# A four-layer graph network on one core: L2's tables made in three phases, table rows stored a step later, filler rows spread, one joint product, one-hots per tile

### What is the reference?

```
L0: relu/norm of x @ W_self.T + b, plus the same of segment_sum(w * x[src], dst) @ W_neigh.T + b
L1: twice: agg = segment_sum(x[src], dst); h = bn(relu((x + agg) @ W1 + b1)); leaky(bn(h @ W2 + b2))
L2: h = concat(x[row], x[col], edge_attr) @ W + b      # W is 384 x 128, row = src, col = dst
    msg = relu(layernorm(h) * gamma + beta);  out = segment_sum(msg, row)
L3: h = x @ kernel; score = exp(clip(leaky([h[t], h[s]] @ attention)));
    out = segment_sum(alpha * h[s], t), alpha = score / sum of scores of the target
```

### What does the change do?

1. Filler spread: `fill_a` gets the index p*33 + j in its column for the other node, `fill_b` the two parts of j*128 + p, by three iotas on GpSimd. SyncE and GpSimd wait for all 7 fill operations.
2. L2's node stage (kind 2) gets steps of its own, `tables`, in `node_pe` and `node_act`. y is transposed into banks 4 and 5 (`y_bank`), xnew into banks 6 and 7 (`turned_bank`), the products always go to banks 0 to 3. At step s TensorE transposes xnew of s-2, then y of s, then multiplies s-2.
3. Joint product: P and Q of a block come from one product of 256 columns. The bias is laid down ahead of it by a product of `ones_h` with `bias2`, a bf16 tile with the bias split over its first rows, for two blocks at a time. `b2c` is now loaded to all partitions, and eight VectorE operations at the start make `bias2`.
4. Table rows stored later: SyncE stores the table rows of s-3, not s-2, at step s, for kinds 2 and 3. `run_steps` writes out as many first steps as that needs.
5. One-hots per tile: in L2's edge stage four VectorE instructions of 128x128 in place of one of 128x512.

```diff
         FILL_A, FILL_B, QUARTER = 33, 22, P // 4
         fill_a = take((FILL_A, EROW))
+        fill_i = fill_a.bitcast(I32)
...
         def run_steps(eng, steps, unroll, lag, step):
-            for s in range(unroll):
-                step(s, s, 0)
-            with eng.Fori(1, steps // unroll) as i:
+            first = max(1, -(-lag // unroll))
+            for s in range(first * unroll):
+                step(s, s % unroll, s // unroll)
+            with eng.Fori(first, steps // unroll) as i:
...
+        y_bank = ps[:, 4:6, :].rearrange("p a b -> p (a b)")[:, 0:BSTEP * D]
+        turned_bank = ps[:, 6:8, :].rearrange("p a b -> p (a b)")[:, 0:BSTEP * D]
...
-                    if kind != 4:
-                        sp.wait_ge(n.pev, g + (n.done + 1))
...
-            run_steps(sp, NSTEPS, 2, 2, step)
+                g, (kk, _) = s - 3, back(k, u, 3, 2)
+                if kind != 4 and live(g, NSTEPS):
+                    sp.wait_ge(n.pev, g + (n.done + 1))
...
+                    sp.dma_start(blocks_of(tab, g), row).then_inc(n.tab[kk], 16)
+            run_steps(sp, NSTEPS, 2, 3, step)
...
+            pool.iota(fill_i[:, :, D + 1], pattern=[[1, FILL_A]], base=0, channel_multiplier=FILL_A).then_inc(s_fillsrc, 1)
+            pool.iota(fill_b[:, :, H3 + 1], pattern=[[1, FILL_B]], base=0, channel_multiplier=0, allow_small_or_imprecise_dtypes=True).then_inc(s_fillsrc, 1)
+            pool.iota(fill_b[:, :, H3 + 2], pattern=[[0, FILL_B]], base=0, channel_multiplier=1, allow_small_or_imprecise_dtypes=True).then_inc(s_fillsrc, 1)
...
+                def tables(s, k, u):
+                    g, (kk, gu) = s - 2, back(k, u, 2, 2)
+                    if live(g, NSTEPS):
+                        act.wait_ge(n.ptr, g + (n.done + 1))
+                        act.activation(proj_t[:, kk], turned_bank, ACT.Copy).then_inc(n.ptrc, 1)
+                    if live(s, NSTEPS):
+                        root(s)
+                    if live(g, NSTEPS):
+                        wait(act, n.tab[kk], gu * 16 + n.half)
+                        act.wait_ge(n.pmm, g + (n.done + 1))
...
-                            if kind == 2:
-                                at = j * 2 * D
-                                pe.matmul(res[:, at:at + D], lhsT=feat, rhs=wc[:, 0, :], start=True, stop=False)
-                                pe.matmul(res[:, at:at + D], lhsT=ones[0:1, :], rhs=b2c[:, :], start=False, stop=True)
-                                m = pe.matmul(res[:, at + D:at + 2 * D], lhsT=feat, rhs=wc[:, 1, :], start=True, stop=True)
...
+                def tables(s, k, u):
+                    g = s - 2
+                    if live(g, NSTEPS):
+                        pe.wait_ge(n.xnew, g + (n.done + 1))
+                        wait(pe, n.ptrc, g + n.done)
+                        for j in range(BSTEP):
+                            m = pe.transpose(turned_bank[:, j * D:(j + 1) * D], xnew[:, k, j], ident[:, :])
+                        m.then_inc(n.ptr, 1)
+                    if live(s, NSTEPS):
+                        wait(pe, n.ch, (s - 1) * 9 + 1 if s else 0)
+                        for j in range(BSTEP):
+                            m = pe.transpose(y_bank[:, j * D:(j + 1) * D], y_all[:, bass.ds(s * (BSTEP * P) + j * P, P)], ident[:, :])
+                        m.then_inc(n.tr, 1)
+                    if live(g, NSTEPS):
+                        pe.wait_ge(n.ptrc, g + (n.done + 1))
+                        wait(pe, n.pev, g + n.done)
...
+                            if j % 2 == 0:
+                                w = min(2, BSTEP - j)
+                                pe.matmul(res[:, at:at + w * 2 * D].rearrange("p (b f) -> p b f", f=2 * D)[:, :, 0:D], lhsT=ones_h[:, :],
+                                          rhs=bias2[:, :].unsqueeze(1).to_broadcast([P, w, D]), start=True, stop=False, skip_group_check=True)
+                            m = pe.matmul(res[:, at:at + 2 * D], lhsT=proj_t[:, k, j * D:(j + 1) * D], rhs=wc_flat[:, 0:2 * D], start=False, stop=True, skip_group_check=True)
...
-                    plain_onehot(p, kk, pst[:, kk, :, 0:1], onehot)
+                    for j in range(G):
+                        ins = dve.tensor_scalar(onehot[:, kk % 4, j], iota[:, :], pst[:, kk, j, 0:1], None, ALU.is_equal)
+                    ins.then_inc(p.oh, 1)
```

More of the change, by code:

```diff
@@ L751, in _ @@
             pool.wait_ge(ranks.ranked, 1)
[L752 removed]
+            pool.wait_ge(s_fillsrc, 7)
             pool.wait_ge(s_fill, FILLED)
@@ L1261, in step @@
                     g, (kk, gu) = s - 1, back(k, u, 1, 2)
-                    front = bank_slot(k)
-                    if live(s, NSTEPS) and kind == 2:
-                        wait(pe, n.pev, s + (n.done - 1))
-                        for j in range(BSTEP):
-                            m = pe.transpose(front[:, j * D:(j + 1) * D], y_all[:, bass.ds(s * (BSTEP * P) + j * P, P)], ident[:, :])
-                        m.then_inc(n.tr, 1)
                     if live(g, NSTEPS):
                         pe.wait_ge(n.xnew, g + (n.done + 1))
-                        if kind == 3:
-                            wait(pe, n.pev, g + (n.done - 1))
+                        wait(pe, n.pev, g + (n.done - 1))
                         for j in range(BSTEP):
@@ L1291, in node_pe @@
                 else:
-                    write_out(NSTEPS, 2, 1, step)
+                    write_out(NSTEPS, 2, 2, tables)
             def gin_pe(l):
@@ L1333, in _ @@
             gin_pe(1)
+            pe.wait_ge(own.bias, 3)
             node_pe(n2, 2)
```

67 lines of the change are left out of this document (41 added, 26 removed).

### What does the profiler show before the change?

The page is one execution under the profiler, slowest core; times in us unless marked ns, Lnnn a source line. Parts: engine busy times, 40 slices in busy tenths (PEclk is TensorE's granted clock), DMA queues, the critical chain, the costliest instruction groups (busy, mean ns, idle before and its releaser), DMA issues.

```text
span 14898.2 us, 185002 instructions
## 1 busy us (share of the span) xinstructions
PE 5807.8 (39%) x42845; PEld 4768.0 (32%) x42846; DVE 6383.8 (43%) x23835; ACT 2071.4 (14%) x8809; POOL 10148.9 (68%) x10600
## 2 busy tenths in 40 slices
PE   7100002556645111111621111167888884444442
PEld 2000002333334000001521111147877774444442
DVE  9201113667765000001721111136777775666666
ACT  0000000000002111111100000015666662000000
POOL 4777777777773777776067777706777773777774
PEclk9655555768865555555555555559999996555555
DMA  4444448111214112111311111134555555333334
GB/s 109 126 126 139 126 141 73 52 50 52 52 51 63 47 46 46 46 46 46 108 23 20 20 20 20 19 51 118 131 129 129 129 128 96 80 80 80 80 80 80
DMA packets 1400759, 1138.69 MB, mean 76 GB/s; under 512 B 445658, under 2 KB 1261153, under 8 KB 1400001
## 3 DMA queue, kind: packets, MB, share of 16 engines
q0 software_dynamic: 335264, 554.74, 17.2%
q1 hardware_dynamic: 1049351, 567.53, 16.3%
q10 hardware_dynamic: 15778, 12.82, 0.3%
HBM read 871.70 MB, written 262.57 MB: 76 GB/s over the span
## 4 chain that ended last, share of the span: by engine, by line
POOL 55%; issue 19%; PE 4%; DVE 4%; DMA 2%; ACT 1%; DVEq 0%; SPq 0%; ACTq 0%; POOLq 0%
POOL work L796 33%; POOL rows_b L811 11%; POOL work L823 11%; DVE work L1843 2%; PE ps L1285 0%; PE ps L1284 0%; DMA work<-h_tab,pay_a 0%; PE ps L1283 0%; DMA work<-edges_a 0%; DVE work L1811 0%; PE ps L1240 0%; DMA work<-q_tab,pay_a 0%; DVE work L1757 0%; PE ps L1208 0%; PE ps L1324 0%
## 5 line engine op out<-in xcount | busy, mean ns | idle before, releaser
L796 POOL DMA_INDIRECT work<-q_tab,pay_a x1760 | 1700.4, 966 | 923.1 <-issue 531.2
L796 POOL DMA_INDIRECT work<-h_tab,pay_a x1760 | 1670.2, 949 | 735.6 <-issue 534.9
L796 POOL DMA_INDIRECT work<-in_x_dram,pay_a x1760 | 1716.1, 975 | 545.2 <-issue 535.8
L811 POOL DMA_INDIRECT rows_b<-work,big x1760 | 1686.5, 958 | 540.1 <-issue 536.1
L823 POOL DMA_INDIRECT work<-z_tab,work x1760 | 1662.9, 945 | 539.3 <-issue 536.1
L764 POOL DMA_INDIRECT edges_a<-work x1660 | 1626.8, 980 | 566.1 <-issue 507.5
L1581 DVE TENSOR_TENSOR big<-big,ps 128x128 f32 (+1 forms) x5280 | 1501.5, 284 | 961.6 <-PE ps L1106 562.3
L1824 DVE TENSOR_SCALAR work<-work,iota_p 128x512 bf16<-128x512 bf16 (+1 forms) x1320 | 563.2, 427 | 2370.1 <-PE ps L1219 1926.1
L1397 PE MATMUL ps<-work 128*128 128x129 f32 x3520 | 917.2, 442 | 1243.2 <-DVE work L1573 1241.2
L1106 PE MATMUL ps<-work 128*128 128x128 f32 x3520 | 751.1, 380 | 1406.4 <-DMA work<-in_x_dram,pay_a 1072.6
L1397 PEld LDWEIGHTS ps<-work 128*128 128x128 f32 x3520 | 788.2, 329 | 1279.8 <-DVE big L1581 1166.7
(11 more groups left out here) (334 smaller groups left out, 12431.8 us busy)
## 6 DMA issues: line engine op xcount, KB each, us to landing
work<-lo_rows SPq DMA_DIRECT2D x1320, 128.0 KB
work<-edges_a SPq DMA_DIRECT2D x440, 256.0 KB
work<-in_edge_attr_dram SPq DMA_DIRECT2D x166, 640.0 KB, 5.0
rows_b<-work SPq DMA_DIRECT2D x80, 550.0 KB, 7.3
work<-rows_b SPq DMA_DIRECT2D x110, 400.0 KB, 3.2
work<-in_x_dram,pay_a POOLq DMA_INDIRECT x1760
rows_b<-work,big POOLq DMA_INDIRECT x1760
work<-z_tab,work POOLq DMA_INDIRECT x1760
```

Source lines behind the costliest of these rows:

```text
L796: pool.indirect_dma_start(out=ring[:, at:at + width], out_offset=None, in_=table, in_offset=bass.IndirectOffsetOnAxis(ap=pay[:, e, 1:2], a ...
L811: pool.indirect_dma_start(out=rows_b, out_offset=bass.IndirectOffsetOnAxis(ap=pos_b[:, s * G + j:s * G + j + 1], axis=0), in_=message[:, k ...
```

### How long did it take before?

| | |
|---|---|
| median of 3 runs | 14887.83 us (14885.27 to 14897.78) |
| the profiled execution | 14900.13 us, span 14898.2 us |
| POOL busy | 10148.9 us, 68% of the span |
| PE busy, mean granted clock | 5807.8 us, 39%; 0.625 |
| DVE, ACT busy | 6383.8 us, 43%; 2071.4 us, 14% |
| chain that ended last | POOL 55%, issue 19%, PE 4%, DVE 4%, DMA 2% |

### What did the forecast say?

GpSimd's indirect DMAs were taken to bound the six long stages, so only what lies between could move. Savings of 105 + 153 + 22 = 280 us gave 14620, or 14608 against the median; 8 in 10 between 14560 and 14700.

### What happened to the run time?

New time over old: 0.9773, so faster.

The changed kernel takes 14557.65 us in the median of 4 runs (14551.76 to 14558.84), the kernel before 14892.81 us beside it (4 runs, 14885.27 to 14909.19): ratio 0.9773, 95% interval 0.9756 to 0.979. That is 335 us less, where 280 were forecast; the time lies 2.35 us under the low end of the range, 14560. The profiled executions differ by 348.3 us in their spans (14898.2 and 14549.9).

What follows compares the result with a forecast made beforehand.

Steps and rivals of the forecast that it cites:

- the L2 table stage: L2 node stage making the tables: reordered steps and joint product save 153 us, bounds 122 and 182.
- the one-hots: L2 edge stage: four small one-hots fit in VectorE's idle time; 0 us, ends -25 and +25.
- Filler spread: Ends of the four gather stages: filler slots asking for different rows save 105 us, bounds 0 and 105.
- Table rows stored later: L3 node stage: VectorE no longer waits for a store; step 8.12 to 6.3 us, 22 us saved, bounds 5 and 28.
- Without it 2 to 3 us a step would come back: L2 node stage: the late store keeps the x load ahead of its need, worth 2 to 3 us a step.
- I take the middle, 9.3 us: L2 node stage: step length taken between 11.4 us at the low clock and 7.4 at the high one.
- the rival given 0.15: L2 node stage: clock high throughout, 7.4 us a step, 309 us saved in all, 14579 us; chance 0.15.
- So TensorE alone sets the step: L2 node stage: in the new order no other engine's wait holds TensorE; a step 7.4 to 11.4 us.
- The high bound: L2 node stage: 182 us saved, with TensorE at the high clock and 7.4 us a step.
- A new wait in the L2 stage for a load or store: L2 node stage: listed as a sign that the forecast was wrong; no size given.
- The rivals with VectorE as the bound: L2 edge stage: four one-hots exceed VectorE's idle time, 220 us come back, 14828 us; chance 0.03.
- with gathers held by each one-hot: L2 edge stage: each one-hot adds 0.34 us to a gather, +598 us, 15206 us; chance 0.02, 0.01 for no change.

Runs made afterwards that it cites:

- the third run: Changed kernel with table rows stored two steps late, not three: gap z to q 246.8 us, a step 11.75 us, gap q to h 163.5 us.
- the eleventh: Kernel before with the joint product and table rows stored three steps late: gap z to q 279.9 us, gap q to h 170.6 us.
- the first run: Changed kernel with the three fp32 products of before, new order kept: gap z to q 271.5 us, a step 13.05 us.
- thirteenth: Changed kernel with three fp32 products, the bias product having 128 rows of weights, not one: gap z to q 197.3 us, a step 7.85 us.
- the sixth run: Kernel before with only the four 128x128 one-hots in the L2 edge stage: 14869.79 us against 14911.01, ratio 0.997.

### Why was the forecast right in most parts and short in its sum?

Two terms failed: the L2 table stage, whose clock was put halfway, and the one-hots, put at nothing. Either miss alone would have left the time inside the range; together they took it 2 us under it. Summed, the ledger's differences from the forecast are 32.5 us in the L2 node stage (185.5 for 153), 26.9 for the one-hots, 6 for filler and late store together (133.4 in four gaps after the L2 stage's 185.5 is taken off, for 127), and 2 in stages that no term names: 280 + 68 = 348.

- *Filler spread* (105 us): 108 measured. The price is right; its reason was put too widely, "128 partitions ask for one row": it takes the same row in all tiles.
- *Table rows stored later* (22 us in L3): 25.2 by the third run, 31 by the eleventh, which is over the upper bound of 28. "Without it 2 to 3 us a step would come back" in L2: 5.1 came back (11.75 against 6.69), 66 us in the gap, because VectorE then waits 6.7 us for each xnew store. The forecast looked at the load, which goes out in time; the store, a third in the same queue, is the late one.
- *The L2 table stage* (153 us): this step failed, "I take the middle, 9.3 us". Measured were a clock of 1.00 from 9775 us on, a step of 6.69 us and 185.5 us for the stage. That is the rival given 0.15. Its 182 us came near, but by the forecast's own terms the bounds are 178 and 126 us, not 182 and 122 (9806 + 13 x 7.4 + 10 = 9912, and 9964 with 11.4). The row that spoke for this rival was seen: a third of the products before have one row of weights. But the L3 stage, whose clock comes and goes, was taken as the model for what remains. The first and thirteenth runs show the weights' part: in the same order and place, 0.73 with one row and 0.98 with 128. Why the L3 stage, without any such product, has 0.72 and this one 1.00 stays open. The forecast also read TensorE's waits in a step before as 5 us; its rows give 1.99 + 0.49 + 1.01 = 3.5. No sum uses that. The trace disagrees with the rule of the Trainium skill (TensorE: Matmul & The Clock Gate, Part 1), by which the clock follows how busy the engine is: in the first run it is busy 145 of 155 us at 0.73, in the changed kernel 56 of 75 at 1.00.
- "*So TensorE alone sets the step*" did not hold at the clock that was met: at 1.00, VectorE's 5.9 us and the store do. The high bound had been worked out on TensorE's path, 7.4 us a step; with 6.69 measured it was 9 us too small, and the product block (3.65 us for 4.15) has 0.5 us a step of that. "A new wait in the L2 stage for a load or store" had been named as a sign of being wrong, and it is there, 9.6 us in 75: it didn't make the stage longer than forecast, but it is what keeps the step above 5.9 us.
- *One-hots* (0, ends -25 and +25): -26.9 in the profile, and the sixth run has the same in the kernel before, so the edit does it alone. In programs with the wide one-hot the stage ran from 2235 to 2328 us, so the size of the gain depends on the draw. The difference of 966 to 949 ns was seen, and that it "could go or double" too; the value of 0 was a guess between ends, and the two misses have the same sign. The rivals with VectorE as the bound, and with gathers held by each one-hot, didn't come.
- *Bias* (0): nothing of it shows. The start is 1.5 us later, where the three iotas stand.

### What carries over to other kernels?

Before pricing a TensorE block, look for products with one row of weights in it: here they made a tile's products take 1.7 times as long at the same clock, and cost the clock itself. Where two edits cut two waits of one loop, price them together: either alone gave 5 us or nothing, both gave some 70. And where a stage's pace is GpSimd's, compare the mean of the same gather between stages: 17 ns over 1760 was a gain to be had, and several profiles are needed to know how much.

### What did the runs show of the hardware?

- fp32 products of 128 columns with 128 rows of weights begin 0.22 us apart at the high clock; with one of one row between two of them, 0.42, 0.41 and 0.33 us apart.
- One table row asked for by all slots of many gathers in turn brings the DMA share from 0.19 to 0.91 and 24 us of delay by the end of a stage; another row in each gather only to 0.51, with no delay; which row it is doesn't matter (0 or 77).
- The indirect DMAs of two scatter stages changed their median by 11 ns for the whole stage (958 and 969 ns) with three more iotas at the program's start; cause open.
- In the changed kernel, a gather of q_tab that had the last addition of beta end between 0.1 and 0.3 us after its beginning was longer than 1.0 us in 103 of 106 cases, any other in 17 of 1654.
- The same program's first four stages came out 6 to 8 us longer each in another profile (edge scatter 2126.4 and 2132.7 us, x gathers 2244.4 and 2251.9 us, for the changed kernel), with a median gather of 944 and 947 ns; cause open.
